# Row statistics on GpSimd, the row sums of the tail on VectorE, first tiles over two queues

## The edit

All statistics of a tile are made on GpSimd: beside eps and the power it now also turns the sign of the mean (`minus_mean`) and multiplies (`nmr`). The scale of 8 that h had in its split is put into the root (`square`), so the first tile needs no scaled copies and the split of h no scale. The row sums of the tail blocks 0 and 1 go from GpSimd to VectorE, the row sum of block 2 stands later on VectorE, and the sum of the counts stands ahead of it. The first x tile is loaded in two halves, one from each of two queues, and the first adjacency tile from ScalarE's queue.

```diff
--- before.py
+++ after.py
@@ -128,11 +128,10 @@
         bn6 = sb("bn6", [P, SETS, 2, 6], F32)
         mv = sb("mv", [P, SETS, 2], F32)
         var_eps = sb("var_eps", [P, SETS], F32)
+        minus_mean = sb("minus_mean", [P, SETS], F32)
         rstd = sb("rstd", [P, SETS], F32)
         minus_half = sb("minus_half", [P, max(n for _, n in STEPS)], F32)
         nmr = sb("nmr", [P, SETS], F32)
-        first_scale = sb("first_scale", [P, 1], F32)
-        first_shift = sb("first_shift", [P, 1], F32)
         zeros = sb("zeros", [P, D], F16)
         sign = sb("sign", [P, 4, R], BF16)
         ones_seen = sb("ones_seen", [P, len(CHUNKS)], F32)
@@ -155,7 +154,7 @@
             cols, bank = HALVES[half]
             return psum[0:rows, bank, cols]
 
-        first_x_in = [sem(f"first_x_in{half}") for half in range(len(HALF_COLS))]
+        first_x_in = sem("first_x_in")
         x_in = [None] + [sem(f"x_in{g}") for g in range(1, len(LOADS))]
         assert LOADS[0] == (0, 1)
         adj_in = [sem(f"adj_in{g}") for g in range(len(LOADS))]
@@ -166,10 +165,10 @@
         spread_done = sem("spread_done")
         var_done = sem("var_done")
         eps_added = sem("eps_added")
+        mean_turned = sem("mean_turned")
         rstd_done = sem("rstd_done")
         half_made = sem("half_made")
         stat_done = sem("stat_done")
-        first_scaled = sem("first_scaled")
         h_made = sem("h_made")
         h_hi_made = sem("h_hi_made")
         h_lo_made = sem("h_lo_made")
@@ -195,15 +194,17 @@
             first, n = LOADS[g]
             nc.sync.dma_start(x[:, first:first + n, :], dram["x_own"][:, first:first + n, :]).then_inc(x_in[g], 16)
 
-        def load_adj(g):
+        def load_first_x(engine, half):
+            cols = HALF_COLS[half]
+            engine.dma_start(x[:, 0, cols], dram["x_own"][:, 0, cols]).then_inc(first_x_in, 16)
+
+        def load_adj(g, engine=nc.sync):
             first, n = LOADS[g]
-            nc.sync.dma_start(adjT[:, first:first + n, :], dram["adjT_own"][:, first:first + n, :]
-                              ).then_inc(adj_in[g], 16)
+            engine.dma_start(adjT[:, first:first + n, :], dram["adjT_own"][:, first:first + n, :]
+                             ).then_inc(adj_in[g], 16)
 
         def sync_loads(sp):
-            for half, cols in enumerate(HALF_COLS):
-                sp.dma_start(x[:, 0, cols], dram["x_own"][:, 0, cols]).then_inc(first_x_in[half], 16)
-            load_adj(0)
+            load_first_x(sp, 0)
             load_x(1)
             load_x(2)
             load_adj(1)
@@ -226,6 +227,18 @@
                 sp.wait_ge(rows_made[b], 1)
                 sp.dma_start(dram["out"][first:first + rows, :], rows_out[0:rows, b, :]).then_inc(stored[b], 16)
 
+        def scales(pool, at, n, batch, square):
+            of = slice(at, at + n)
+            pool.wait_ge(var_done, batch + 1)
+            nc.gpsimd.tensor_scalar(var_eps[:, of], mv[:, of, 1], EPS, square, ALU.add, ALU.mult).then_inc(eps_added, 1)
+            nc.gpsimd.tensor_scalar(minus_mean[:, of], mv[:, of, 0], -1.0, 1.0, ALU.mult, ALU.mult
+                                    ).then_inc(mean_turned, 1)
+            pool.wait_ge(eps_added, batch + 1)
+            nc.gpsimd.tensor_tensor(rstd[:, of], var_eps[:, of], minus_half[:, 0:n], ALU.pow).then_inc(rstd_done, 1)
+            pool.wait_ge(mean_turned, batch + 1)
+            pool.wait_ge(rstd_done, batch + 1)
+            nc.gpsimd.tensor_tensor(nmr[:, of], minus_mean[:, of], rstd[:, of], ALU.mult).then_inc(stat_done, 1)
+
         def pool_tiles(pool):
             def split_weight(k):
                 pool.wait_ge(w_in, 16)
@@ -241,7 +254,7 @@
             nc.gpsimd.memset(minus_half[:], -0.5).then_inc(half_made, 1)
             pool.wait_ge(half_made, 1)
             for s, (t, n) in enumerate(STEPS):
-                root(pool, t, n, s)
+                scales(pool, t, n, s, H_SCALE ** -2)
                 if 0 <= s - W_STEP < C:
                     split_weight(s - W_STEP)
             pool.wait_ge(bias_in, 16)
@@ -249,12 +262,15 @@
                 nc.gpsimd.tensor_tensor(x1[:, b, :], x[:, b, :], bias[:], ALU.add).then_inc(bias_added, 1)
 
         def pool_rows(pool):
-            for b in range(len(BLOCKS)):
-                root(pool, T + b, 1, len(STEPS) + b)
-                if b > 0 and b < LAST:
-                    pool.wait_ge(h2_made, b)
-                    nc.gpsimd.tensor_tensor(rows_out[:, b - 1, :], h2[:, b - 1, :], x1[:, b - 1, :], ALU.add
-                                            ).then_inc(rows_made[b - 1], 1)
+            for b in range(LAST):
+                scales(pool, T + b, 1, len(STEPS) + b, 1.0)
+            at = T + LAST
+            pool.wait_ge(var_done, len(STEPS) + len(BLOCKS))
+            nc.gpsimd.tensor_scalar(var_eps[:, at:at + 1], mv[:, at:at + 1, 1], EPS, 1.0, ALU.add, ALU.mult
+                                    ).then_inc(eps_added, 1)
+            pool.wait_ge(eps_added, len(STEPS) + len(BLOCKS))
+            nc.gpsimd.tensor_tensor(rstd[:, at:at + 1], var_eps[:, at:at + 1], minus_half[:, 0:1], ALU.pow
+                                    ).then_inc(rstd_done, 1)
 
         act_counts = [0]
 
@@ -284,7 +300,7 @@
                 ring_free(t, n)
                 act.wait_ge(h_made, t + n)
                 bank, slot = C + t % H_RING, t % RING
-                nc.scalar.activation(h_hi[:, slot:slot + n, :], psum[:, bank:bank + n, :], ACT.Copy, scale=H_SCALE
+                nc.scalar.activation(h_hi[:, slot:slot + n, :], psum[:, bank:bank + n, :], ACT.Copy
                                      ).then_inc(h_hi_made, 1)
 
             def adj_high(s):
@@ -296,12 +312,14 @@
                 nc.scalar.activation(a_hi[:, slot:slot + n, :], adjT[:, t:t + n, :], ACT.Copy,
                                      scale=ADJ_SCALE).then_inc(a_hi_made, 1)
 
+            load_first_x(act, 1)
+            load_adj(0, act)
             act.wait_ge(constants, 1)
             nc.scalar.activation(sign[:, 0, 0:1], ones[:], ACT.Copy)
             adj_high(0)
-            act.wait_ge(first_scaled, 2)
-            nc.scalar.activation(h_hi[:, 0, :], x[:, 0, :], ACT.Relu, bias=first_shift[:],
-                                 scale=first_scale[:]).then_inc(h_hi_made, 1)
+            act.wait_ge(stat_done, 1)
+            nc.scalar.activation(h_hi[:, 0, :], x[:, 0, :], ACT.Relu, bias=nmr[:, 0:1],
+                                 scale=rstd[:, 0:1]).then_inc(h_hi_made, 1)
             make_h(0)
             for s, (t, n) in enumerate(STEPS):
                 if s > 0:
@@ -323,36 +341,19 @@
                 nc.scalar.activation(h2[:, b, :], x1[:, b, :], ACT.Relu, bias=nmr[:, T + b:T + b + 1],
                                      scale=rstd[:, T + b:T + b + 1]).then_inc(h2_made, 1)
 
-        def root(pool, at, n, batch):
-            pool.wait_ge(var_done, batch + 1)
-            nc.gpsimd.tensor_scalar(var_eps[:, at:at + n], mv[:, at:at + n, 1], EPS, 1.0, ALU.add, ALU.mult
-                                    ).then_inc(eps_added, 1)
-            pool.wait_ge(eps_added, batch + 1)
-            nc.gpsimd.tensor_tensor(rstd[:, at:at + n], var_eps[:, at:at + n], minus_half[:, 0:n], ALU.pow
-                                    ).then_inc(rstd_done, 1)
-
-        def shift(dve, at, n, batch):
-            dve.wait_ge(rstd_done, batch + 1)
-            nc.vector.scalar_tensor_tensor(out=nmr[:, at:at + n], in0=mv[:, at:at + n, 0], scalar=-1.0,
-                                           in1=rstd[:, at:at + n], op0=ALU.mult, op1=ALU.mult).then_inc(stat_done, 1)
-
         def dve_tiles(dve):
             def x_spread(t):
                 if t == 0:
-                    for half, cols in enumerate(HALF_COLS):
-                        dve.wait_ge(first_x_in[half], 16)
-                        ins = nc.vector.bn_stats(bn6[:, t, half, :], x[:, t, cols])
-                    ins.then_inc(spread_done, 1)
-                    return
-                dve.wait_ge(x_in[LOAD_OF[t]], 16)
+                    dve.wait_ge(first_x_in, 16 * len(HALF_COLS))
+                else:
+                    dve.wait_ge(x_in[LOAD_OF[t]], 16)
                 nc.vector.bn_stats(bn6[:, t, 0, :], x[:, t, :]).then_inc(spread_done, 1)
 
             def x_variances(s):
                 first, n = STEPS[s]
                 dve.wait_ge(spread_done, first + n)
                 for k in range(first, first + n):
-                    parts = bn6[:, k, :, :].rearrange("p k n -> p (k n)") if k == 0 else bn6[:, k, 0, :]
-                    ins = nc.vector.bn_aggr(mv[:, k, :], parts)
+                    ins = nc.vector.bn_aggr(mv[:, k, :], bn6[:, k, 0, :])
                 ins.then_inc(var_done, 1)
 
             def adj_low(s):
@@ -368,9 +369,8 @@
                 bank, slot = C + t % H_RING, t % RING
                 dve.wait_ge(h_hi_made, s + 1)
                 dve.wait_ge(h_made, t + n)
```

(28 more changed lines are left out.)

## What the kernel has to compute

```python
h = relu(layernorm(x))                          # x: 3327 x 512
x = x + adj @ (h @ weight) + bias               # adj: 3327 x 3327, weight: 512 x 512
h = relu(layernorm(x))
x = x + graph_attention(h, adj)                 # weighted by softmax over the places where adj is 1
...
def layernorm(x):                               # over the 512 columns, eps 1e-5
    return (x - mean(x)) / sqrt(var(x) + eps)
```

## Where the time went without the edit

| | |
|---|---|
| time, median of 3 runs | 94.26 us (94.21 to 94.45) |
| the profiled execution: its own time | 93.83 us |
| the profiled execution: span of its slowest core | 92.6 us (cores 91.8 to 92.6) |
| PE busy | 72.7 us (79%), 390 instructions |
| DVE busy | 66.6 us (72%), 129 instructions |
| ACT busy | 62.4 us (67%), 88 instructions |
| POOL busy | 37.2 us (40%), 61 instructions |
| chain that ended last: issue, POOL, DVE, PE | 24%, 24%, 23%, 10% |

### One profiled run, no edit

How to read it: one execution, slowest core, us unless ns; L and a number is a source line. 1 busy time by engine, 2 the same in 40 slices (tenths; PEclk the granted TensorE clock), 3 DMA queues, 4 the chain that set the end, 5 groups by cost and what they waited for, 6 DMA issues and landing times.

```text
span 92.6 us, 1514 instructions; the slowest of 8 cores (91.8 to 92.6 us)
## 1 busy us (share of the span) xinstructions
PE 72.7 (79%) x390; PEld 37.4 (40%) x390; DVE 66.6 (72%) x129; ACT 62.4 (67%) x88; POOL 37.2 (40%) x61
## 2 busy tenths in 40 slices
PE   1994648593999999999999999999999999900000
PEld 0331224231555555555555454545555444800000
DVE  2325777697999999998989889999135165485843
ACT  2408399499999999999999499975044394570300
POOL 1030522303203031888888881599600002628030
PEclk9999999999999999999999999999999999996555
DMA  0999999999999999999940000000000000030331
GB/s 11 154 220 261 326 282 344 330 345 330 358 313 340 322 361 310 329 333 321 278 61 7 0 4 0 0 7 0 7 4 4 7 4 0 7 117 7 113 113 28
DMA packets 5251, 14.72 MB, mean 159 GB/s; under 512 B 592, under 2 KB 1360, under 8 KB 5104
## 3 DMA queue, kind: packets, MB, share of 16 engines
q1 hardware_dynamic: 5232, 14.52, 50.5%
HBM read 13.66 MB, written 0.85 MB: 157 GB/s over the span
## 4 chain that ended last, share of the span: by engine, by line
issue 24%; POOL 24%; DVE 23%; PE 10%; ACT 7%; DMA 7%; SPq 2%; DVEq 1%; POOLq 1%; ACTq 0%
POOL rstd L331 11%; DVE bn L348 9%; DMA x<-x_own 7%; POOL w_hi L235 4%; POOL var_eps L328 4%; PE psum L458 3%; POOL w_lo L238 3%; PE psum L462 3%; PE psum L459 3%; DVE nmr L336 3%; DVE bn L420 3%; DVE x_own L415 3%; ACT sign L266 2%; POOL w_raw L232 2%; DVE mv L355 2%
## 5 line engine op out<-in xcount | busy, mean ns | idle before, releaser
L458 PE MATMUL psum<-a_hi,h_hi 128*128 128x416 f16 x104 | 35.2, 339 | 4.3 <-DVE a_lo L362 1.6
L459 PE MATMUL psum<-a_lo,h_hi 128*128 128x416 f16 x104 | 35.2, 339 | 0.0
L462 PE MATMUL psum<-a_hi,h_lo 128*128 128x416 f16 x104 | 21.9, 339 | 2.5 <-DVE h_lo L371 2.4
L328 POOL TENSOR_SCALAR var_eps<-mv 128x2 f32<-128x2 f32 (+1 forms) x19 | 3.7, 193 | 46.9 <-DVE mv L355 29.5
L275 ACT ACTIVATE psum<-x,nmr,rstd 128x512 f32<-128x512 f32 x26 | 19.3, 771 | 3.5 <-DVE nmr L336 3.5
L371 DVE SCALAR_TENSOR_TENSOR h_lo<-psum,h_hi 128x1024 f16<-128x1024 f32 (+1 forms) x15 | 16.2, 1082 | 0.7 <-issue 0.7
L348 DVE BATCH_NORM_STATS2 bn<-x 128x6 f32<-128x512 f32 x25 | 16.1, 681 | 0.2 <-DMA x<-x_own 0.2
L458 PEld LDWEIGHTS psum<-a_hi,h_hi 128*128 128x128 f16 x104 | 10.1, 97 | 14.9 <-issue 7.4
L296 ACT ACTIVATE a_hi<-adjT 128x832 f16<-128x832 f32 (+1 forms) x15 | 11.9, 795 | 5.0 <-DMA adjT<-adjT_own 5.0
L462 PEld LDWEIGHTS psum<-a_hi,h_lo 128*128 128x128 f16 x104 | 9.9, 97 | 11.6 <-issue 4.2
L362 DVE SCALAR_TENSOR_TENSOR a_lo<-adjT,a_hi 128x832 f16<-128x832 f32 (+1 forms) x15 | 13.6, 904 | 1.3 <-ACT a_hi L296 1.3
(11 more groups left out here) (37 smaller groups left out, 51.3 us busy)
## 6 DMA issues: line engine op xcount, KB each, us to landing
x<-x_own SPq DMA_DIRECT2D x11, 512.0 KB, 14.8
adjT<-adjT_own SPq DMA_DIRECT2D x11, 416.0 KB, 17.3
w_raw<-w SPq DMA_DIRECT2D x1, 1024.0 KB, 20.3
adjT<-adjT_own SPq DMA_DIRECT2D x4, 208.0 KB, 6.6
x<-x_own SPq DMA_DIRECT2D x3, 256.0 KB, 6.1
out<-rows_out SPq DMA_DIRECT2D x3, 256.0 KB, 2.0
x<-x_own SPq DMA_DIRECT2D x2, 128.0 KB, 2.5
bias<-b SPq DMA_DIRECT2D x1, 256.0 KB, 18.9
```

The costliest lines, as they stand in the source:

```text
L458: nc.tensor.matmul(g_acc[c], hi, a_hi[:, t % RING, :], start=(t == 0), stop=False)
L459: nc.tensor.matmul(g_acc[c], hi, a_lo[:, t % RING, :], start=False, stop=False)
L462: return nc.tensor.matmul(g_acc[c], h_lo[:, t % RING, c * P:(c + 1) * P], a_hi[:, t % RING, :], start=False, stop=(t == T - 1))
```

## Timing with the edit

Run time went down by 6.0%.

| | before | after |
|---|---|---|
| time, median of 4 runs | 94.24 us | 88.69 us (88.47 to 88.82) |
| ratio after / before | | 0.9404, 95% interval 0.9379 to 0.9428 |
| profiled execution: its own time; span of its slowest core | 93.83; 92.6 us | 88.47; 87.0 us |
| VectorE busy | 66.6 us, 129 instructions | 60.8 us, 110 instructions |
| GpSimd busy | 37.2 us, 61 instructions | 43.7 us, 95 instructions |

The kernel is 5.6 us faster. On the slowest profiled cores 4.7 us of it lie in the tail (16.47 less 11.77) and 0.9 us ahead of it (74.41 less 73.53). Mean over the eight cores, the tail starts 1.2 us earlier; the tail stretch is the same on all of them. Medians and ratios here leave out the one execution that was slow, 89.64 us in experiment 6.

The account below looks back on a forecast made before the run. VectorE was taken to set the end in the tail, with TensorE having hardly a gap after 23 us. From 94.26 us, less 4.4 (tail), plus 0.3 (stores), less 0.6 (start), gives 89.6 us, range 88.0 to 91.0.

Parts of the forecast that it names:

- The size of the tail: After the last aggregation matmul, VectorE sets the end; 5.9 minus 1.5 us makes it some 4.4 us earlier.
- 5.9 us of waits and nmr off VectorE: In the tail, three waits for GpSimd's root (3.5 us) and making nmr (2.4 us) leave VectorE.
- 1.5 us of sums onto it: In the tail, VectorE takes two more row sums of 0.69 us each; the ones-sum (0.16 us) moves ahead.
- the longer GpSimd chain hides behind VectorE's next block: In the tail, two more small GpSimd operations, about 0.2 us each, cost VectorE no time.
- The 0.3 us kept back for stores that come closer together: At the kernel's end, the closer stores take 0.3 us off the gain.
- The stretched nmr: In the tail before, nmr takes 1.14 us twice instead of 0.16 because a GpSimd row sum runs beside it.
- GpSimd's pace in the weight steps: While splitting the weight, GpSimd goes from 4.55 to about 5.0 us a step; ScalarE passes some delay on.
- The feared way to a slower end: GpSimd starves ScalarE and TensorE in four weight steps, 1.3 us each: 95.3 us; chance of slower 0.04.
- What was kept of the start: In the aggregation, TensorE could be about 1.5 us earlier at 23 us; 0.6 us of that is kept.
- The step that failed is the loads: At the start, the first adjacency tile is issued half a microsecond earlier on a second queue; DMA engines shared and full.

Follow-up runs that it names:

- experiment 6: The changed kernel with both halves of the first x tile on one queue, only the first adjacency tile on ScalarE's queue: 88.26 us against 94.47, ratio 0.9321.

## Afterwards

### Why the prediction was right, and where it missed

**The main cause is that VectorE no longer stands still in the tail.** Before, after each of three row blocks VectorE waited 1.16 or 1.17 us for GpSimd's root and then made nmr itself. With nmr on GpSimd, VectorE goes on with the next block, and the root is made beside that. With only the three row sums and the sum of the counts moved, and nmr left on VectorE at 0.16 us a block, the kernel took 92.65 us against 94.17 before, and the stretch from VectorE's first residual add to its last row sum was 15.31 us. With nmr moved as well it took 89.12 us and 11.76 us, the stretch of the changed kernel. Only 0.5 us of these 3.5 is nmr's own work; the rest is the standing still. Moving nmr alone, with the row sums where they were, gave 90.54 us and 12.98 us, but that takes off VectorE also the 2.0 us by which nmr was stretched. The whole tail part, with the aggregation and the loads untouched, carries 5.0 of the 5.6 us by time and 4.7 by the trace (16.47 less 11.76 us).

**The size of the tail** was said to be 4.4 us: 5.9 us of waits and nmr off VectorE, 1.5 us of sums onto it. It was 4.7, and that it came so close is in part luck, as two terms missed in opposite ways. The sums cost about 0.4 us instead of 1.5: the one of block 0 takes 0.6 us ahead of block 2, and the last block, from its first add to the last row sum, got 0.2 us shorter (5.44 to 5.21 us), as two sums run while the last root is made. Against that, VectorE now waits 0.79 us for ScalarE's h of block 0, a wait that the prediction put at nothing: it said that the longer GpSimd chain hides behind VectorE's next block, and for this row sum it does not. The 0.3 us kept back for stores that come closer together were not needed: from the end of the last row sum to the end of the span it is 1.7 us in both kernels.

**The stretched nmr.** On two of the three blocks before, nmr took 1.14 us instead of 0.16, and the prediction put that on the GpSimd row sum beside it. With that sum moved away nmr took 0.16 us on all three. The Trainium skill, "GPSIMD Engine Reference", Key points, says that GpSimd shares its SBUF interfaces with VectorE and contends with VectorE instructions that have two SBUF inputs. The traces agree: nmr has two (mv, rstd) and went to 1.14 us, bn_stats with one kept 0.69 us beside a GpSimd row sum of 1.27 us.

**GpSimd's pace in the weight steps** was foretold at 5.0 us a step and the stall of ScalarE behind it too: it measured 4.98 us on the slowest core (4.7 to 5.1 on the others), ScalarE waited 1.75 us for nmr in step 12, and TensorE 0.97 us ahead of the last step. The two operations themselves add less than the 0.45 us foretold, 0.3 us from the start of eps to the start of the split (46.05 to 47.48 us; before, 45.67 to 46.79); the rest is GpSimd operations that take longer in one step than in another, as w_lo with 1.16 or 1.85 us. So the hit on 5.0 is in part luck. With the split spread over more steps both waits vanished and the kernel took 87.68 us against 88.69, so this pace costs about 1 us. The feared way to a slower end, a stall of 1.3 us in each of four steps, did not come.

**What was kept of the start** was said to be 0.6 us. By time, the statistics of the aggregation gave 1.3 us (the tail part alone 89.12 us, the changed kernel with its loads on one queue 87.83), and the loads took 0.9 back, which leaves 0.4. The spans of the slowest cores in the profiled executions give 2.0 us (88.1 to 86.1) and also 0.9 us back (86.1 to 87.0), which leaves 1.1: the time is 1.0 us longer than that span with the tail part alone and 1.5 us in the changed kernel, and where that comes from is open. By either count the aggregation gave over twice the 0.6 us and the loads, put at nothing, took a good part of it back. That the sum came near is luck.

**The step that failed is the loads.** The prediction put their cost at nothing: the first adjacency tile is issued half a microsecond earlier on a second queue. It came later: the first a_hi starts at 7.34 us (mean of the cores) against 6.21 before. With the loads put back on one queue the changed kernel took 87.83 us against 88.69, so this part costs about 0.9 us (0.6 by the ratios to the kernel before, 0.9404 and 0.9340, whose intervals don't overlap). The start of step 4 on TensorE still moved up, from between 22.2 and 23.1 us to between 19.8 and 22.2, where VectorE no longer waits for roots; no run tests that cause by itself. What carries the cost to the end is, as far as the traces show, the weight more than the first tile: the weight lands 0.8 us later, GpSimd waits for it on all cores, runs without a gap from there, and the aggregation ends 28.8 to 29.8 us after its first split of the weight, whether the first tiles come on two queues or on one. The share of the late first tile was not measured. The Trainium skill, "DMA: Bandwidth & Descriptors", Issuing engines are not separate DMA queues, says that issuing from several engines only saves the time to initiate the transfers, as all run on the same DMA engines. The traces agree that nothing is gained beyond the start, and show a loss: 247 GB/s from 5 to 12 us with two queues against 273 with one, and the weight is issued 0.5 us later. Why the rate falls stays open. With only the adjacency tile on the second queue the rate was low too (237 GB/s) and the weight as late, though the tile itself came at 4.89 us; yet the ratio of that kernel to the one before, 0.9321, is near that with the loads on one queue. So which of the two transfers costs stays open.

The forecast of 89.6 us was 0.9 us too high: by the traces 0.3 us each for the tail's size, the stores and what was kept of the start.

### What to carry to other kernels

Where one engine makes a number from another's tiny result only to pass it on, let the producer make it: the 0.16 us of work per block were worth little, but with the 1.16 us of standing still per block the move was worth 3.5 us of the tail's 4.7. Put work whose inputs are long ready where the engine would wait for its own last result. Before loading an auxiliary engine further, look for the stretch in which it runs without a gap, and move its other work out of it; and ask of an early transfer whether a later one, here the weight, sets the pace and arrives later for it.

### What the runs showed of the hardware that was not expected

- GpSimd and VectorE stretch each other's instructions in both directions. GpSimd's last root took 0.88 us instead of 0.55 while VectorE's row sum (two SBUF inputs) ran from 82.76 us, and its eps ahead of that 0.47 us instead of 0.19. Elsewhere in the kernel after, a root of two columns took 1.47 us instead of 0.70 beside VectorE's a_lo.
- Two queues filled the first 5 us better (127 against 101 GB/s, mean of the cores) and the next 7 us worse (247 against 273 GB/s), with the DMA engines about as busy in those 7 us (0.92 against 0.95).
